# Spectral layer of a graph network: the two products with the basis as float32 matmuls of one graph each, instead of float32r matmuls of two graphs in high and low halves

### What does this kernel compute?

```python
def _L3_gnn_ref(features, A, W1, b1, W2, b2):
    deg = jnp.sum(A, axis=0) + jnp.sum(A, axis=1) - jnp.diagonal(A)
    d_inv_sqrt = jnp.where(deg > 0, jax.lax.rsqrt(deg), 0.0)
    L = jnp.diag(deg) - A
    L_norm = d_inv_sqrt[:, None] * L * d_inv_sqrt[None, :]
    _, U = jnp.linalg.eigh(L_norm)                       # U: 64 x 64
    agg = jnp.einsum('mn,bnd->bmd', U.T, features)       # "mix"
    h = jax.nn.relu(agg @ W1 + b1)                       # project1, 256 -> 128
    out = h @ W2 + b2                                    # project2, 128 -> 256
    return jnp.einsum('nm,bmd->bnd', U, out)             # "back"

x = _layernorm(x + _L3_gnn_ref(x, adj, W1, b1, W2, b2), axis=-1)
```

### What does the change do?

U and UT become float32, 128x64: the basis stands in both halves of the partitions. The mix is 32 float32 matmuls of 64x64 a group (`mix_graphs`), each in one of four places of the array, read straight from the normalized rows; the back product is four matmuls with 512 columns each, one in each place. High and low halves of the rows, of U and UT and of project2's result are no longer made (`rows_hi`, `rows_lo`, `oh`, `ol`), nor are the zeros beside the basis. Columns of a group stand in another order between mix and back (`BACK_ORDER`, `ax_by_half`), and in the first and the last group project1 works in two halves of the columns. Both projections stay products of three matmuls.

```diff
+def mix_graphs(t, out_ps, rows, matrices, ch, order=range(TILES)):
+
+    for r, at in enumerate(order):
+        for o in (0, N):
+            for b in range(2):
+                k = slice(b * N, (b + 1) * N)
+                i = t.matmul(out_ps[o:o + N, b, ch, at], rows[k, r, ch * P + o:ch * P + o + N], matrices[b],
+                             start=True, stop=True, tile_position=(b * N, o))
+    return i
...
-        self.all = two("wo", [P, C, D]), two("sw1", [P, C, P]), two("sw2", [P, D]), two("U", [P, P]), two("UT", [P, P])
+        self.all = two("wo", [P, C, D]), two("sw1", [P, C, P]), two("sw2", [P, D])
+        self.bases = tuple(ctx.enter_context(nc.sbuf_tensor(name, [P, 2 * P], F32)) for name in ("U", "UT"))
...
+        U, UT = (z[:, 0:N] for z in low.bases)
...
+        ax_by_half = [[z.rearrange("p k (b x) -> p b k x", b=2) for z in pair_of] for pair_of in ax]
+        BACK_ORDER = [r % 2 * 2 + r // 2 for r in range(TILES)]
+        os_ = [hid[:, (8 + u) * 1024:(9 + u) * 1024].rearrange("p (r d) -> p r d", d=D) for u in range(2)]
...
-        ps_mix = flat[0].rearrange("p (k n) -> p k n", k=C)
+        ps_mix = flat[0].rearrange("p (b k x) -> p b k x", b=2, k=C)
...
-                p.tensor_tensor(rows_of[g % 2][1], tiles_of(g), rows_of[g % 2][0].bitcast(F32), ALU.subtract).then_inc(xl, 1)
...
-            for basis in U + UT:
-                a.activation(basis[:, :], zero[:, :], ACT.Copy).then_inc(zeroed, 1)
...
-                        for h in (slice(0, N), slice(N, P)):
-                            a.activation(basis[0][h, h], ps[h, :], ACT.Copy).then_inc(u_hi, 1)
-
-            def rows_hi(g):
-                act.wait_ge(na.out, g + 1)
-                if g >= 2:
-                    act.wait_ge(mix, g - 1)
-                a.activation(rows_of[g % 2][0], tiles_of(g), ACT.Copy).then_inc(xh, 1)
+                        a.activation(basis, ps, ACT.Copy).then_inc(u_copied, 1)
...
-                        a.activation(os_[g % 2][0], ps_p2[:, :, :], ACT.Copy).then_inc(oh, 1)
+                        a.activation(os_[g % 2], ps_p2[:, :, :], ACT.Copy).then_inc(od, 1)
...
-                    for basis, ps in ((U, ps_u), (UT, ps_ut)):
-                        for h in (slice(0, N), slice(N, P)):
-                            v.tensor_tensor(basis[1][h, h], ps[h, :], basis[0][h, h].bitcast(F32), ALU.subtract).then_inc(u_lo, 1)
...
-                        v.tensor_tensor(os_[g % 2][1], ps_p2[:, :, :], os_[g % 2][0].bitcast(F32), ALU.subtract).then_inc(ol, 1)
...
-                    for r in range(0, TILES, 2):
+                    for b in range(2):
                         if g == LAST:
-                            pe.wait_ge(ol_half, r // 2 + 1)
-                        i = product(t, ps_b[:, r:r + 2, :], (UT[0][:, :], UT[1][:, :]),
-                                    (o_hi[:, r:r + 2, :], o_lo[:, r:r + 2, :]), True, True)
+                            pe.wait_ge(od_half, b + 1)
+                        for half in range(2):
+                            k = slice(half * N, (half + 1) * N)
+                            i = t.matmul(ps_b[b * N:(b + 1) * N, 2 * half:2 * half + 2, :], UT[k, :], os_[g % 2][k, 2 * b:2 * b + 2, :],
+                                         start=True, stop=True, tile_position=(half * N, b * N))
...
-                    for k in range(C):
+                    parts = [slice(b * 256, (b + 1) * 256) for b in range(2)] if g in ENDS else [slice(0, GROUP)]
+                    for b, part in enumerate(parts):
                         if g in ENDS:
-                            pe.wait_ge(axl_half, C * ENDS.index(g) + k + 1)
...
-                    mix_tiles(t, ps_mix, rows_of[it % 2], U).then_inc(mix, 1)
+                    for ch in range(C):
+                        i = mix_graphs(t, ps_y[0], tiles_of(it), (U[0:N], U[N:P]), ch, BACK_ORDER)
+                    i.then_inc(mix, 1)
```

More of the change, by code:

```diff
@@ L2275, in attention_and_spectral @@
         na, ns = RowNorm(nc, ctx, sem, "n3", c["pool_chain"]), RowNorm(nc, ctx, sem, "n4", c["pool_chain"])
-        w, w1s, w2s, U, UT = low.all
+        w, w1s, w2s = low.all
+        U, UT = (z[:, 0:N] for z in low.bases)
         b1r, b2r, b1s, b2s = sb("sb1_raw", [BIAS, P]), sb("sb2_raw", [BIAS, D]), sb("sb1", [BIAS, P], F32R), sb("sb2", [BIAS, D], F32R)
-        Z2, Q2, zero = sb("Z2", [N, P]), sb("Q2", [N, P]), sb("s_zero", [P, P])
+        Z2, Q2, _ = sb("Z2", [N, P]), sb("Q2", [N, P]), sb("s_room", [P, P])
         ones_raw, ones = sb("s_ones_raw", [BIAS, GROUP]), sb("s_ones", [BIAS, GROUP], F32R)
@@ L2292, in operands @@
                      place[:, at + (2 * u + 1) * width:at + (2 * u + 2) * width]) for u in range(2)]
-        rows_of = [tuple(z.rearrange("p (r d) -> p r d", d=D) for z in pair_of) for pair_of in operands(0, 1024)]
         ax = [tuple(z.rearrange("p (k n) -> p k n", k=C) for z in pair_of) for pair_of in operands(4096, 1024)]
-        os_ = [tuple(z.rearrange("p (r d) -> p r d", d=D) for z in pair_of) for pair_of in operands(8192, 1024)]
+        ax_by_half = [[z.rearrange("p k (b x) -> p b k x", b=2) for z in pair_of] for pair_of in ax]
+        BACK_ORDER = [r % 2 * 2 + r // 2 for r in range(TILES)]
+        os_ = [hid[:, (8 + u) * 1024:(9 + u) * 1024].rearrange("p (r d) -> p r d", d=D) for u in range(2)]
         hs = operands(12288, 512)
@@ L2309, in attention_and_spectral @@
         ps_z, ps_u, ps_ut = ps_o[0][0:N, 0, 0:N], ps_o[1][:, 0, 0:N], ps_o[1][:, 2, 0:N]
-        z_done, z_copied, bases, zeroed, u_hi, u_lo = (sem("ev_" + n) for n in ("z", "z_copied", "bases", "zeroed", "u_hi", "u_lo"))
+        z_done, z_copied, bases, u_copied = (sem("ev_" + n) for n in ("z", "z_copied", "bases", "u_copied"))
         built, summed, by_act, by_dve = (sem("nw_" + n) for n in ("pair", "summed", "act_copied", "dve_copied"))
@@ L2313, in attention_and_spectral @@
         ym, yh, yl, proj = (sem("at_" + n) for n in ("y", "y_hi", "y_lo", "project"))
-        xh, xl, mix, axh, axl, p1, hh, hl, p2, oh, ol, back, stored = (sem("s_" + n) for n in (
-            "x_hi", "x_lo", "mix", "ax_hi", "ax_lo", "project1", "h_hi", "h_lo", "project2", "o_hi", "o_lo", "back", "stored"))
+        mix, axh, axl, p1, hh, hl, p2, od, back, stored = (sem("s_" + n) for n in (
+            "mix", "ax_hi", "ax_lo", "project1", "h_hi", "h_lo", "project2", "o", "back", "stored"))
         x2v, ov = (z.rearrange("(g t p) d -> g p t d", p=P, t=TILES) for z in (x2, out))
@@ L2330, in attention_and_spectral @@
         ENDS, TILE_HALVES = (0, LAST), (slice(0, TILES // 2), slice(TILES // 2, TILES))
-        axh_half, axl_half, p2_half, oh_half, ol_half = (sem("s_" + n) for n in (
-            "ax_hi_half", "ax_lo_half", "p2_half", "o_hi_half", "o_lo_half"))
+        axh_half, axl_half, p2_half, od_half = (sem("s_" + n) for n in ("ax_hi_half", "ax_lo_half", "p2_half", "o_half"))
         def on_sync(sp):
@@ L2338, in on_sync @@
             sp.dma_start(w2_raw, w2).then_inc(w_in, 16)
-            sp.wait_ge(cleared, 4)
+            sp.wait_ge(cleared, 3)
             for row in (0, 32):
@@ L2359, in on_gpsimd @@
             p.memset(ones_raw[:, :], 1.0).then_inc(cleared, 1)
-            p.memset(zero[:, :], 0.0).then_inc(cleared, 1)
             p.memset(na.power[:, :], -0.5).then_inc(power_set, 1)
@@ L2375, in on_gpsimd @@
             pool.wait_ge(power_set, 2)
-            def rows_lo(g):
-                pool.wait_ge(xh, g + 1)
-                p.tensor_tensor(rows_of[g % 2][1], tiles_of(g), rows_of[g % 2][0].bitcast(F32), ALU.subtract).then_inc(xl, 1)
-            for g in range(LAST - 2):
+            for g in range(GROUPS):
                 na.params(p, pool, g)
[L2382 to L2387, removed]
             for g in range(GROUPS):
-                if g + 3 < GROUPS:
-                    rows_lo(g + 3)
                 ns.params(p, pool, g)
@@ L2398, in high @@
                 a.activation(part_of, source, ACT.Copy).then_inc(w_hi, 1)
-            act.wait_ge(cleared, 4)
-            for basis in U + UT:
-                a.activation(basis[:, :], zero[:, :], ACT.Copy).then_inc(zeroed, 1)
+            act.wait_ge(cleared, 3)
             high(ones[:, :], ones_raw[:, :])
@@ L2419, in on_scalar @@
                     act.wait_ge(bases, 1)
-                    act.wait_ge(zeroed, 4)
                     for basis, ps in ((U, ps_u), (UT, ps_ut)):
-                        for h in (slice(0, N), slice(N, P)):
-                            a.activation(basis[0][h, h], ps[h, :], ACT.Copy).then_inc(u_hi, 1)
-            def rows_hi(g):
-                act.wait_ge(na.out, g + 1)
-                if g >= 2:
-                    act.wait_ge(mix, g - 1)
-                a.activation(rows_of[g % 2][0], tiles_of(g), ACT.Copy).then_inc(xh, 1)
+                        a.activation(basis, ps, ACT.Copy).then_inc(u_copied, 1)
             act.wait_ge(w_lo, 5)
@@ L2434, in on_scalar @@
                 a.activation(yt_by_node[u][0], by_node[u], ACT.Copy).then_inc(yh, 1)
```

(53 more changed lines are left out.)

### Where does the old version spend its time?

One profiled execution on the slowest core, in us unless ns is written; L12 is line 12 of the kernel. 1 busy time (PEld: TensorE's weight loads), 2 busy tenths in 40 slices (PEclk: granted clock), 3 DMA queues, 4 the chain that ended last, 5 costly groups with the idle time before them and its releaser, 6 DMA issues. The chain is left out here.

```text
span 1983.5 us, 32204 instructions
## 1 busy us (share of the span) xinstructions
PE 1897.9 (96%) x11545; PEld 1603.6 (81%) x11545; DVE 1510.7 (76%) x3968; ACT 1151.2 (58%) x1795; POOL 656.1 (33%) x1672
## 2 busy tenths in 40 slices
PE   7999999999999999999999999999799899799996
PEld 7888888888899999988877778877699434479896
DVE  6988875656667677878888889868566589789675
ACT  4555555455445455544354367657576688557675
POOL 2444431223233432000000056566544000108775
PEclk9999999999999999999999999999799999899998
DMA  3102001001000000010000043113212000014022
GB/s 119 33 23 74 1 1 43 0 1 43 1 1 1 1 1 1 1 43 1 1 1 1 1 154 107 64 41 98 75 65 76 1 1 1 11 32 131 23 75 85
DMA packets 61534, 71.13 MB, mean 36 GB/s; under 512 B 3767, under 2 KB 55102, under 8 KB 61374
## 3 DMA queue, kind: packets, MB, share of 16 engines
q1 hardware_dynamic: 61374, 69.07, 10.9%
HBM read 43.90 MB, written 25.17 MB: 35 GB/s over the span
## 5 line engine op out<-in xcount | busy, mean ns | idle before, releaser
L2054 ACT ACTIVATE l_gates<-l_acc,l_b 128x512 f32<-128x512 f32 (+1 forms) x408 | 240.1, 620 | 84.3 <-PE l_acc L480 82.2
L478 PE MATMUL l_acc<-l_x_hi,l_w1x_hi 128*128 128x336 f32 (+1 forms) x544 | 186.8, 343 | 1.0 <-ACT l_gates L2054 0.8
L480 PE MATMUL l_acc<-l_x_lo,l_w1x_hi 128*128 128x336 f32 (+1 forms) x544 | 187.6, 345 | 0.0
L479 PE MATMUL l_acc<-l_x_hi,l_w1x_lo 128*128 128x336 f32 (+1 forms) x544 | 187.3, 344 | 0.0
L478 PE MATMUL l_acc<-l_x_hi,l_w0x_hi 128*128 128x512 f32 x464 | 181.5, 391 | 3.4 <-ACT l_gates L2054 3.4
L1943 ACT ACTIVATE l_x_hi<-hT 128x512 fp32r<-128x512 f32 (+1 forms) x112 | 82.4, 787 | 174.1 <-PE l_acc L480 174.1
L479 PE MATMUL l_acc<-l_x_hi,l_w0x_lo 128*128 128x512 f32 x464 | 180.6, 389 | 0.0
L480 PE MATMUL l_acc<-l_x_lo,l_w0x_hi 128*128 128x512 f32 x464 | 180.6, 389 | 0.0
L2064 ACT ACTIVATE l_gates<-l_cell 128x512 f32<-128x512 f32 (+1 forms) x112 | 63.8, 569 | 169.1 <-DVE l_cell L2115 139.5
L249 POOL TENSOR_TENSOR bi_shifted<-bi_shifted 32x126 f32<-32x126 f32 (+61 forms) x62 | 18.1, 291 | 418.8 <-DVE bi_shifted L236 418.8
L1271 ACT ACTIVATE leaky<-sc_g 128x1024 f32<-128x1024 f32 x128 | 121.2, 1031 | 17.2 <-PE sc_g L1392 16.8
(11 more groups left out here) (529 smaller groups left out, 6150.5 us busy)
## 6 DMA issues: line engine op xcount, KB each, us to landing
xin<-in_x_t SPq DMA_DIRECT2D x16, 512.0 KB, 3.7
hidB<-in_x SPq DMA_DIRECT2D x16, 512.0 KB, 4.8
x<-hT SPq DMA_DIRECT2D x16, 512.0 KB, 3.2
hidB<-x SPq DMA_DIRECT2D x16, 512.0 KB, 3.9
x<-hidB SPq DMA_DIRECT2D x16, 512.0 KB, 2.9
attention_residual<-x SPq DMA_DIRECT2D x16, 512.0 KB, 3.9
out_x<-hT SPq DMA_DIRECT2D x16, 512.0 KB, 2.9
l_rawx<-in_wih SPq DMA_DIRECT2D x4, 1024.0 KB, 5.4
```

Source lines behind the costliest of these rows:

```text
L478: t.matmul(out, left[0], right[0], start=start, stop=False)
L479: t.matmul(out, left[1], right[0], start=False, stop=False)
L480: return t.matmul(out, left[0], right[1], start=False, stop=stop)
L2054: i = a.activation(gates[:, j, q, 0:n], acc[:, j, q, 0:n], FUNC[q], bias=b[:, o:o + 1])
```

### How long did it take before?

| | before |
|---|---|
| median of 3 runs | 1984.88 us (1981.94 to 1985.35) |
| profiled execution: span | 1983.5 us |
| TensorE matmul busy | 1897.9 us (96%) |
| VectorE busy | 1510.7 us (76%) |
| ScalarE busy | 1151.2 us (58%) |
| GpSimd busy | 656.1 us (33%) |
| mean granted TensorE clock | 0.984 |

### What was predicted before the run?

The prediction took TensorE to bound the kernel where the change acts. Sixteen steps, each 1.85 us shorter (29.6 us), plus about 1 us elsewhere, less some loss in the first steps, gave about -30 us: 1954.5 us, range 1948 to 1961.

### Did it help?

Run time went down by 1.6%.

The changed kernel takes 1950.3 us (median of 4 runs, 1948.35 to 1954.35) for 1985.12 us of the kernel before beside it (median of 4, 1981.94 to 1985.41). The ratio is 0.9838, 95% interval 0.982 to 0.9856. The profiled execution spans 1950.2 us for 1983.5 us.

The account below looks back on a forecast made before the run.

Parts of the forecast that it names:

- TensorE sets the step: Steady spectral step: TensorE never waits, and 7.63 us pass from one mix to the next.
- The mix would take 1.2 us for 2.63: Spectral step's mix: 1.2 us with passages to and from full-size matmuls, from the attention's like product at 1.09 us.
- The back product would take 1.0 us for 1.44: Spectral step's back product: four matmuls, one in each quarter of the array, estimated at 1.0 us for 1.44.
- The stated way to lose: Back product: wide float32 matmuls don't overlap, back 3.8 us, step 8.6, kernel about 2000 us; chance of slower 0.04.
- The step would be 5.8 us, sixteen times 1.85 us less: Spectral stage: mix 1.2, back 1.0 and projections 3.56 make 5.8 us; sixteen steps save 29.6 us.
- lost in the first steps: First spectral steps: some of the saving is lost where other waits stand; no size given.
- No other engine takes over: Spectral step: VectorE falls to 4.3 us, ScalarE to 5.5, under 5.8; GpSimd loses its low half of the rows.
- About 1 us at the stage's ends and in the build stage: Last group loses a low half before its back product, build stage four small VectorE subtractions: about 1 us.

### Why was the prediction right?

It said 1954.5 us (1948 to 1961), 30 us less; the kernel took 1950.3 us for 1985.12, 35 us less.

The main cause: in the steady steps of the spectral stage TensorE is busy without a gap, and the change shortens its two products with the basis from 4.07 us of a step to 2.15, so that the step falls from 7.63 us to 5.71. From the first step's copy of the mix to the last that is 27.25 us of the 33.3 between the profiled spans. The order of the mix's matmuls shows the mechanism: with the same 32 matmuls grouped by place, so that most neighbours in the queue can't overlap, the mix alone goes from 0.98 to 2.5 us, the step to 7.24 us and the kernel to 1974.0 us.

- **TensorE sets the step.** Right. It is busy for 90 of 90 us before and 34 of 34 us after, in the steady part.
- **The mix would take 1.2 us for 2.63, read off the attention layer's product of the same form.** Right: 0.98 us from its first matmul to the next product, and 0.1 us for the passage into small places. The passage back to full size costs about 0.2 us more, half of it behind the back product; the two products with both passages came to 2.15 us for the 2.2 of the forecast. With the mix alone changed the kernel took 1960.2 us (ratio 0.9891).
- **The back product would take 1.0 us for 1.44 if its four wide matmuls overlap.** Right: 0.97 us, with about 0.1 us of the passage out in it. The stated way to lose, four wide products one after another and 2000 us, did not occur: the four stood in the queue as neighbours at four different places.
- **The step would be 5.8 us, sixteen times 1.85 us less.** Slightly pessimistic: 5.71, 1.92 less. Some of it was lost in the first steps, as was said: fifteen steps brought 27.25 us, and not 28.8.
- **No other engine takes over.** Right in its outcome (VectorE is busy for 4.4 us of the new step, ScalarE for 4.6, GpSimd for 3.3), but said with too little weight, above all on GpSimd, of which it gave no number. With the passes of all three engines put back and TensorE's products left short, the kernel took 1963.7 us and the step 6.36 us, set by GpSimd: 2.35 us of low half and 4.01 us of the norm's parameters, with no wait for another engine. With GpSimd's pass out and the other two in, it took 1959.3 us and the step 6.18 us: a low half that VectorE made too late, in a sequence held up behind ScalarE's pass, held TensorE back in every second step. So a third of the step's gain (0.65 of 1.92 us) needed the lifted passes. Before, when the step was 7.63 us, TensorE waited for none of them in the steady steps.
- **About 1 us at the stage's ends and in the build stage.** The term that was sized too small: 4.2 us between the two profiles, and so most of the 4 us between forecast and result. The tail behind the last copy of the mix fell by 2.4 us. The first attention product starts 1.8 us earlier, of which 0.65 us is there before anything that was changed; which part of the rest the four zero fills on ScalarE and the four subtractions on VectorE brought was not tried. The medians lie 34.8 us apart and the profiled spans 33.3; the other 1.5 us is within the spread of the runs.

A reason that the prediction did not have: it spoke of the mix as a faster form, without saying what makes it faster. With both products in float32 at full size, with block-diagonal bases and no four places, the kernel took 1969.9 us (ratio 0.9937) and the step 7.07 us. Float32 by itself is worth 0.56 us of a step: the mix gains 0.85 us by it, because its matmuls on halves have only 128 columns and still start every 0.11 us, hardly sooner than those of 256 columns (0.12), and the back product, with its 512 columns, loses 0.29. The four places are worth 1.36.

### What carries over to other kernels?

A block-diagonal operand wastes half the array in each direction; products of 64x64 at four places take the waste back, but in full only if neighbours in the queue stand at different places: with the mix grouped by place, the step (7.24 us) was even longer than with float32 at full size (7.07 us). When an engine that never waits is made faster, add up the time of each other engine in one step from start to start, small instructions too, and compare it with the new step: here passes for which TensorE never waited at 7.63 us a step would have held it at 6.36. A sum below the new step is not enough: with GpSimd's pass left out, VectorE and ScalarE were busy for about 5.5 us a step each, and their waits for one another still made it 6.18.

A product on high and low halves costs three matmuls and two passes of other engines; where its matmuls have few columns, read their start-to-start times before taking it for cheaper than float32.

### What was not expected of the hardware?

- Overlap of matmuls at different places depends on their order: 32 float32 matmuls of 64x64 take 0.98 us with neighbours at different places and 2.5 us in blocks of four at the same place. The Trainium skill, TensorE: Matmul & The Clock Gate, section Part 3: Packing small matmuls — row/col tiling, has matmuls start and end strictly in their order. The trace agrees only in part: grouping by place does hold later matmuls back, but with the mix grouped the back product's first three records start 0.05 us ahead of the mix's last three (1896.65 and 1896.70; a float32 matmul shows as two records), so by this measurement a matmul at a free place can start a little ahead of its turn.
- A float32r matmul (the high and low halves are of this type) of 128 columns costs nearly what one of 256 does: in the kernel before, starts lie 0.11 us apart in the mix and 0.12 us in the second projection. These rows of its mix and of its second projection show it:

```profile
1893.98 0.27 PE L479 MATMUL as_y<-U_hi,spectral_operands 128*128 128x128 f32 x1
1894.10 0.27 PE L480 MATMUL as_y<-U_lo,spectral_operands 128*128 128x128 f32 x1
1894.21 0.28 PE L478 MATMUL as_y<-U_hi,spectral_operands 128*128 128x128 f32 x1
...
1898.11 0.28 PE L479 MATMUL as_o<-sw_hi,spectral_operands 128*128 128x256 f32 x1
1898.23 0.28 PE L480 MATMUL as_o<-sw_lo,spectral_operands 128*128 128x256 f32 x1
```

  The first matmul of each mix is an exception: it starts at 1893.92 and the second 0.06 us later. From there on each matmul starts 0.06 us behind its own weight load (LDWEIGHTS, on the engine PEld), and the weight loads start every 0.11 us. That points to the weight loads as what sets the 0.11 us, but no run tried it. The weight loads of the second and third of the mix's rows above:

```profile
1894.04 0.19 PEld L480 LDWEIGHTS as_y<-U_lo,spectral_operands 128*128 128x128 f32 x1
1894.15 0.19 PEld L478 LDWEIGHTS as_y<-U_hi,spectral_operands 128*128 128x128 f32 x1
```

- The passage from matmuls at full size to small places costs about 0.1 us, and the way back about 0.2: 0.3 us in a step of 5.71. With float32 matmuls at full size, where the places don't change, neither showed.
